# Where the maxima of the next step stand between the score tiles of an attention step

## The chip, the cores and the metric
One core of one Trainium2 chip runs the whole kernel. The metric is the device time of one execution in microseconds (us).

## The reference, cut to what matters
Four batches (b), each of 512 query tokens `x` and 1024 context tokens, all of width 256. One cross-attention layer of eight heads of width 64, then a feed-forward block of width 768 with quantized weights and activations:

```python
xn, ln = layer_norm(ctx, gamma_x, beta_x), layer_norm(latents, gamma_l, beta_l)
q = ln @ Wq; k_x, v_x = split(xn @ Wkv); k_l, v_l = split(ln @ Wkv)
k_x = rope_rotate_k(k_x)
k, v = concat(k_x, k_l), concat(v_x, v_l)          # 1024 + 512 keys
attn = softmax(q * scale @ k.T)
x = x + (attn @ v) @ Wo
x = x + ffn(layer_norm(x))
```

The softmax needs, for each query and head, the maximum over all 1536 keys before the exponentials.

## The kernel before, in words
The attention is 16 steps (`STEPS`), one for each batch and pair of heads; n is the step, p = n % 4 the pair. A step has three groups (`GROUPS`, g = 0, 1, 2) of four score tiles (`GT`). Score tile kt of a step is 128 keys by 512 queries for both heads, with keys on the partitions: four passes of two matmuls (line 478; high and low parts of keys and queries, and a fourth pass that subtracts the maximum of each query, out of `down`). ScalarE takes its exponential into one of six buffers `prob` (line 577). GpSimd adds up the exponentials (`add`, lines 926 and 929), and TensorE multiplies them by the values into bank `O` (line 490).

The maxima of step n + 1 are formed during step n: a unit of maxima is 128 queries against 512 keys, one pass of two matmuls with queries on the partitions (line 457), and VectorE reduces it (line 753). Units 4g to 4g + 3 belong to group g: they read the keys of chunk g, the query part of the unit, and in group 0 the keys `kh` that VectorE forms at the end of the group 2 before (`turned`, line 745), in group 1 those that it forms at the end of group 0.

The work of a group on TensorE is: the four score tiles with the units between them, then the jobs of the group (`phase_jobs`: keys and queries of the next steps, values, output products, layer norm transposes), then the four products with the values (`values`), and after group 2 the sums (`SUM`). ScalarE, VectorE, GpSimd and SyncE (which issues the DMAs that turn the keys, line 335) have their own lists in the same order.

What ties them together is the ring: three PSUM tiles of 1024 columns. Score tiles, units, and rows of jobs (two jobs share a row, one half each) take them in turn, in the order in which `place` lists them, which is TensorE's order. Whoever takes turn r waits until turn r - 3 has been read: a score tile by ScalarE, a unit by VectorE, a job by its readers (`free`, lines 376 to 387). One job in some groups has the bank `J0` of its own, outside the ring; in groups 2 it is the first job (if the last is no V job) or the last.

Below, T0 to T3 are the score tiles of a group and M0 to M3 its units. Before the change every group's order is T0, T1, M0, T2, M1, T3, M2, M3, then the jobs. So T2 waits for the exponential of T0, M1 for that of T1, T3 for maximum M0, M2 for the exponential of T2, M3 for maximum M1, and the first row of jobs for the exponential of T3. TensorE's list of a group is at lines 504 to 515, VectorE's at 840 to 850. The last step has no units.

Of the kernel before, what the change touches and what calls it, by code (L numbers as in the profile page):

```python
# [39 lines left out]
GT = KT // GROUPS  # L40
# [47 lines left out]
def phase_maxima(n, g):  # L88

    if n + 1 >= STEPS:  # L90
        return {}
    return {i: [4 * g + u for u in us] for i, us in ((1, [0]), (2, [1]), (3, [2, 3]))}


FIRST = [("LN", 0, 0, 0), ("LN", 0, 0, 1), ("Q", 0), ("LN", 0, 1, 0), ("LN", 0, 1, 1), ("K", 0, 2), ("MAX", 0, 0), ("K", 0, 0),
# [14 lines left out]
def place():  # L110
# [35 lines left out]
    for n in range(STEPS):  # L146
        for g in range(GROUPS):
            for i in range(GT):
                whole(("T", n, GT * g + i))
                for u in phase_maxima(n, g).get(i, []):  # L150
                    whole(("MAX", n + 1, u))
            ks = phase_jobs(n, g)
            jobs(ks, None if not g or not ks or (n, g) == (STEPS - 1, GROUPS - 1) else ks[-1] if g == 2 and ks[-1][0] == "V" else ks[0])
        job(("SUM", n), 0)
# [55 lines left out]
def build_attention(nc, shared, x, ctx_in, g_x, b_x, g_l, b_l, Wq, Wkv, Wo, Wg, Wu, Wd, cos, sin, eye):  # L210
    wgh, wgl, wdh, wdl, xs, fb, ident, early = shared
    with ExitStack() as st:
# [156 lines left out]
        def _(pe):  # L369
# [134 lines left out]
            for n in range(STEPS):  # L504
                for g in range(GROUPS):
                    for i in range(GT):
                        scores(n, GT * g + i)
                        for u in phase_maxima(n, g).get(i, []):
                            maximum(n + 1, u)
                    for k in phase_jobs(n, g):  # L510
                        job(k)
                    if (n, g) == (STEPS - 1, GROUPS - 1):
                        job(("SUM", n))
                    for i in range(GT):
                        values(n, GT * g + i)
                if n < STEPS - 1:
                    job(("SUM", n))
# [160 lines left out]
        def _(dve):  # L678
# [161 lines left out]
            for n in range(STEPS):  # L840
                b, p = divmod(n, PAIRS)
                for g in range(GROUPS):
                    for i in range(GT):
                        for u in phase_maxima(n, g).get(i, []):
                            maximum(n + 1, u)
                        if g == 1 and i == 2 and n:
                            low_out(n - 1)
                    jobs = phase_jobs(n, g)
                    for k in jobs:
                        job(k)  # L850
                    if g == 0 and n and p != 2:
                        norm_out(n - 1)
                    if b + 1 < B and (p, g) in STATS_AT and g:
                        stats(b + 1, STATS_AT[p, g])
                    if (n, g) in W_SCALE:
                        block_scales(W_SCALE[n, g])
                    if (n, g) in W_ROUND:
                        round_weights(W_ROUND[n, g])
                    for k in jobs:
                        if k[0] == "K" and k[2] < 2:  # L860
                            turned(k[1], k[2])
                    if (n, g) in TOKEN_STATS:
                        token_stats(TOKEN_STATS[n, g])
                    if g == 0 and n and p == 2:
                        norm_out(n - 1)
                    if b + 1 < B and (p, g) in STATS_AT and not g:
                        stats(b + 1, STATS_AT[p, g])
# [552 lines left out]
```

## Time and profile before

| | us |
|---|---|
| median of 3 runs | 929.11 |
| the runs | 926.85 to 929.6 |
| the profiled execution | 926.25 |
| its span, first to last instruction | 924.3 |
| TensorE busy | 817.0 |
| VectorE busy | 676.7 |
| GpSimd busy | 590.5 |
| ScalarE busy | 482.1 |

The span holds loading and the first maxima (to about 50 us), the 16 steps (to about 740 us) and the feed-forward block. PE stands for TensorE's matmuls, PEld for its weight loads, DVE for VectorE, ACT for ScalarE, POOL for GpSimd. Tiles are named by the program: `ring` is the PSUM ring, `mx` the maxima, `prob` the exponentials (two of their six buffers are part of `xs`), `early` and `rot` the keys before and after they are turned.

### The profile page before, as it was taken

The page shows a single profiled execution, that of the slowest core. Times are in us where ns is not written, and L with a number is a line of the kernel's source. Part 1 is how long each engine was busy: PE and PEld are TensorE (multiplying, and loading weights), DVE is VectorE, ACT ScalarE, POOL GpSimd, SP SyncE. Part 2 cuts the span into 40 slices and gives each one's busy share as a digit, 9 for nine tenths or more (in the row PEclk, how much of TensorE's full clock was granted, in tenths as well). Part 3 has the DMA queues.
Part 4 walks back from the last instruction along what each step waited for, and adds up shares of the span by engine and source line. Part 5 has one row for each costly group of instructions (what it writes and reads, how often), then busy time and mean ns, then how long its engine had stood idle before and what let it go on. Part 6 is the DMA issues. An engine that isn't in the chain of part 4 may idle for free. (4 is left out here: it accounts for less than half of the span.)

```text
span 924.3 us, 12924 instructions
## 1 busy us (share of the span) xinstructions
PE 817.0 (88%) x4779; PEld 529.6 (57%) x4779; DVE 676.7 (73%) x783; ACT 482.1 (52%) x688; POOL 590.5 (64%) x349
## 2 busy tenths in 40 slices
PE   7799998999999989999998999999889869962088
PEld 4555655566555555655655565655545558752088
DVE  6855868766777687758757786878877475699975
ACT  5354565635355655544555635354438434798650
POOL 3569877677778676778878586789887600251300
PEclk9899999999999999999999999999999979995589
DMA  8110000001000100010000002000010000000002
GB/s 275 35 58 12 13 12 13 12 12 60 9 25 1 24 0 23 13 58 12 12 12 12 13 12 80 12 12 13 15 43 1 1 1 1 0 1 0 0 25 68
DMA packets 19405, 23.19 MB, mean 25 GB/s; under 512 B 3600, under 2 KB 13968, under 8 KB 19344
## 3 DMA queue, kind: packets, MB, share of 16 engines
q1 hardware_dynamic: 18112, 22.29, 8.3%
q8 instruction: 40, 0.66, 0.3%
q10 hardware_dynamic: 1232, 0.07, 0.1%
q14 instruction: 21, 0.17, 0.1%
HBM read 11.87 MB, written 2.10 MB: 15 GB/s over the span
## 5 line engine op out<-in xcount | busy, mean ns | idle before, releaser
L753 DVE TENSOR_REDUCE mx<-ring 128x2 f32<-128x1024 f32 x192 | 229.2, 1220 | 117.7 <-PE ring L457 117.7
L929 POOL TENSOR_TENSOR acc<-acc,prob 128x1024 f32<-128x1024 f32 x96 | 230.5, 2401 | 34.9 <-ACT prob L577 22.4
L577 ACT ACTIVATE prob<-ring 128x1024 f32<-128x1024 f32 x128 | 127.3, 1023 | 131.9 <-PE ring L478 131.9
L929 POOL TENSOR_TENSOR acc<-acc,xs 128x1024 f32<-128x1024 f32 x47 | 115.1, 2449 | 5.8 <-POOL acc L929 2.5
L478 PE MATMUL ring<-qh,kh 64*128 64x512 f32 x384 | 91.1, 470 | 16.9 <-DVE mx L753 16.6
L577 ACT ACTIVATE xs<-ring 128x1024 f32<-128x1024 f32 x64 | 63.9, 1026 | 62.1 <-PE ring L478 62.1
L478 PEld LDWEIGHTS ring<-qh,kh 64*128 64x128 f32 x384 | 36.1, 184 | 87.3 <-issue 38.1
L457 PE MATMUL ring<-kh,qh 64*128 64x512 f32 x384 | 79.1, 433 | 2.3 <-ACT kh L551 1.2
L478 PE MATMUL ring<-qh,kl 64*128 64x512 f32 x384 | 76.6, 394 | 0.0
L478 PE MATMUL ring<-ql,kh 64*128 64x512 f32 x384 | 76.3, 393 | 0.0
L913 POOL TENSOR_TENSOR kcos<-kcos,rot 128x512 f32<-128x512 f32 x32 | 41.1, 1285 | 52.7 <-DVE kh L745 52.7
L910 POOL TENSOR_TENSOR rot<-rot,cs 128x512 f32<-128x512 f32 x32 | 41.1, 1285 | 41.9 <-DMA rot<-early 41.8
L490 PE MATMUL O<-prob,early 128*64 128x512 f32 x256 | 59.8, 598 | 0.0
L490 PE MATMUL O<-prob,vals 128*64 128x512 f32 x256 | 59.8, 598 | 0.0
L1212 POOL TENSOR_TENSOR f_G<-f_G,xs 128x2048 f32<-128x2048 f32 x3 | 13.8, 4597 | 67.2 <-DVE xs L1308 67.2
L457 PEld LDWEIGHTS ring<-kh,qh 64*128 64x128 f32 x384 | 36.8, 189 | 31.6 <-DVE mx L753 8.5
L373 PE MATMUL ring<-wgh,wdh 128*128 128x512 f32 x90 | 39.4, 438 | 14.1 <-ACT prob L577 6.1
L770 DVE RECIPROCAL rinv<-J 128x512 f32<-128x512 f32 x15 | 50.2, 3347 | 0.0
L926 POOL TENSOR_TENSOR acc<-prob 128x1024 f32<-128x1024 f32 x16 | 38.2, 2386 | 12.9 <-ACT prob L577 10.4
L555 ACT ACTIVATE early<-ring 128x512 f32<-128x512 f32 x29 | 17.3, 598 | 51.2 <-PE ring L373 51.2
L915 POOL TENSOR_TENSOR kl<-kcos,kh 128x512 fp32r<-128x512 f32 x32 | 41.3, 1291 | 2.5
L1104 PE MATMUL f_bank<-f_yh,wgh 128*128 128x512 f32 x96 | 38.4, 400 | 4.2 <-ACT early L1141 2.0
(257 smaller groups left out, 2007.5 us busy)
## 6 DMA issues: line engine op xcount, KB each, us to landing
rot<-early SPq DMA_DIRECT2D x128, 64.0 KB, 2.0
toks<-in_ctx SPq DMA_DIRECT2D x8, 512.0 KB, 5.0
out<-xs SPq DMA_DIRECT2D x8, 256.0 KB, 2.1
xs<-in_x SPq DMA_DIRECT2D x1, 1536.0 KB, 14.8
vals<-in_L_xattn_Wkv SPq DMA_DIRECT2D x2, 512.0 KB, 9.6
toks<-in_L_ffn_w_gate SPq DMA_DIRECT2D x1, 768.0 KB, 5.1
toks<-in_L_ffn_w_up SPq DMA_DIRECT2D x1, 768.0 KB, 7.8
cs<-in_L_ffn_w_down SPq DMA_DIRECT2D x1, 768.0 KB, 4.6
```

The costliest lines, as they stand in the source:

```text
L373: mm = pe.matmul(out, a(k), c(k), start=i == 0, stop=i == len(steps) - 1)
L457: mm = pe.matmul(M[:, h * 512:(h + 1) * 512], qh[n % 2][s, qt * 128:(qt + 1) * 128], kh[n % 2][s, c * 512:(c + 1) * 512], start=True, stop ...
L478: mm = pe.matmul(S[:, h * 512:(h + 1) * 512], a[s, cols], c[s, :], start=i == 0, stop=i == 3)
L490: mm = pe.matmul(O[64 * h:64 * h + 64, :], vals[p // 2][:, kt, p % 2 * 128 + 64 * h:][:, 0:64], prob[t % NP][:, h * 512:(h + 1) * 512], st ...
L577: nc.scalar.activation(prob[t % NP], ring[TURN["T", n, kt] % 3][:, :], ACT.Exp).then_inc(exp_done, 1)
L753: dve.tensor_reduce(mx[:, :, qt, c], M[:, :].rearrange("p (h k) -> p h k", h=2), AX.X, ALU.max).then_inc(max_done, 1)
L770: dve.reciprocal(rinv[:, :], J[BANK[k]]).then_inc(job_done[BANK[k]], 1)
L910: pool.tensor_tensor(rot[i], rot[i], sin_s[:, i * NQ:(i + 1) * NQ], ALU.mult).then_inc(sin_done[i], 1)
L913: pool.tensor_tensor(kcos[i], kcos[i], rot[i], ALU.add).then_inc(k_full[i], 1)
L915: pool.tensor_tensor(lo, kcos[i], hi.bitcast(F32), ALU.subtract).then_inc(k_lo[i], 1)
L929: pool.tensor_tensor(acc[:, :], acc[:, :], prob[t % NP], ALU.add).then_inc(add_done, KT - end if kt == end else 1)
L1104: mm = pe.matmul(o[:, :], a[:, (kt * 2 + g) * FF + ot * 128:][:, 0:128], c[:, kt * TOK + n * 512:][:, 0:512], start=i == 0, stop=i == len( ...
```

## The change
In groups 0 and 2 of a step, one unit follows each score tile: T0, M0, T1, M1, T2, M2, T3, M3, then the jobs. Group 1 keeps its order. So in groups 0 and 2 M1 waits for the exponential of T0, T2 for maximum M0, M2 for the exponential of T1, T3 for maximum M1, M3 for the exponential of T2, the first row of jobs for maximum M2 and the second for the exponential of T3.

```diff
@@ -89,7 +89,8 @@
 
     if n + 1 >= STEPS:
         return {}
-    return {i: [4 * g + u for u in us] for i, us in ((1, [0]), (2, [1]), (3, [2, 3]))}
+
+    return {i: [4 * g + u for u in us] for i, us in (((1, [0]), (2, [1]), (3, [2, 3])) if g == 1 else ((i, [i]) for i in range(GT)))}
```

## Rows read from the trace of the kernel before

**Rows 1.** The page: busy time and share of the span of each engine.
```profile
PE 817.0 (88%) x4779; PEld 529.6 (57%) x4779; DVE 676.7 (73%) x783; ACT 482.1 (52%) x688; POOL 590.5 (64%) x349
```

**Rows 2.** Waits of TensorE: line, waited for: us in total, times, longest us.
```profile
PE ring L478 <- DVE mx L753: 16.6, 10, 3.4
...
PE ring L373 <- ACT prob L577: 6.1, 15, 0.7
...
PE ring L373 <- ACT xs L577: 4.4, 11, 0.4
```

**Rows 3.** Timeline of TensorE, group 0 of step 7: start, us, what [idle before].
```profile
353.33 0.50 PE L478 MATMUL ring<-qh,kh 64*128 64x512 f32 x2
353.66 0.39 PE L478 MATMUL ring<-qh,kl 64*128 64x512 f32 x2
...
354.35 0.40 PE L478 MATMUL ring<-qh,kh 64*128 64x512 f32 x2
...
355.26 0.40 PE L457 MATMUL ring<-kh,qh 64*128 64x512 f32 x2
355.64 0.50 PE L478 MATMUL ring<-qh,kh 64*128 64x512 f32 x2
...
356.98 0.50 PE L478 MATMUL ring<-qh,kh 64*128 64x512 f32 x2
...
358.02 0.87 PE L457 MATMUL ring<-kh,qh 64*128 64x512 f32 x4
359.30 0.51 PE L373 MATMUL ring<-wgh,wdh 128*128 128x512 f32 x1 [0.41 <-ACT prob L577]
```

**Rows 4.** Timeline of ScalarE, the exponentials of that group.
```profile
354.56 1.94 ACT L577 ACTIVATE prob<-ring 128x1024 f32<-128x1024 f32 x2 [2.18 <-PE ring L478]
...
358.22 1.02 ACT L577 ACTIVATE prob<-ring 128x1024 f32<-128x1024 f32 x1 [0.31 <-PE ring L478]
```

**Rows 5.** Timeline of VectorE, the maxima of that group.
```profile
355.70 1.23 DVE L753 TENSOR_REDUCE mx<-ring 128x2 f32<-128x1024 f32 x1 [2.31 <-PE ring L457]
...
358.50 2.36 DVE L753 TENSOR_REDUCE mx<-ring 128x2 f32<-128x1024 f32 x2 [0.17 <-PE ring L457]
```

**Rows 6.** Timeline of TensorE, group 2 of step 6: last two units, first job.
```profile
343.39 0.89 PE L457 MATMUL ring<-kh,qh 64*128 64x512 f32 x4
344.20 0.50 PE L373 MATMUL J<-wgh,wdh 128*128 128x512 f32 x1
```

**Rows 7.** Timeline of TensorE, group 0 of step 0: M0 and the first job.
```profile
53.06 0.50 PE L457 MATMUL ring<-kh,qh 64*128 64x512 f32 x2 [0.48 <-DVE kh L745]
...
57.19 0.50 PE L373 MATMUL ring<-wgh,wdh 128*128 128x512 f32 x1 [0.65 <-ACT prob L577]
```

**Rows 8.** Timelines of VectorE and TensorE, starts of steps 13 and 14.
```profile
614.40 0.68 DVE L745 TENSOR_TENSOR kh<-kcos,rot 128x512 fp32r<-128x512 f32 x1
...
614.90 0.50 PE L478 MATMUL ring<-qh,kh 64*128 64x512 f32 x2
...
661.70 2.32 DVE L753 TENSOR_REDUCE mx<-ring 128x2 f32<-128x1024 f32 x2
...
662.95 0.50 PE L478 MATMUL ring<-qh,kh 64*128 64x512 f32 x2 [2.20 <-DVE mx L753]
...
665.31 0.80 PE L373 MATMUL ring<-wgh,wdh 128*128 128x512 f32 x1 [0.26 <-ACT prob L577]
```

**Rows 9.** Timelines of VectorE and GpSimd, end of group 0 of step 6.
```profile
320.06 1.52 DVE L711 TENSOR_TENSOR wgl<-fb,wgh 128x512 fp32r<-128x512 f32 x1 [2.08 <-ACT fb L546]
...
319.76 1.27 POOL L910 TENSOR_TENSOR rot<-rot,cs 128x512 f32<-128x512 f32 x1 [1.38 <-DMA rot<-early]
```

**Rows 10.** A wait in group 1 of step 6; stretches: us, busy, PEclk, DMA, GB/s.
```profile
329.57 0.80 PE L478 MATMUL ring<-qh,kh 64*128 64x512 f32 x2 [3.37 <-DVE mx L753]
...
330.00:333.00 3.00, 3.00 (x15) 1.98 (x14) 2.13 (x3) 1.02 (x1) 2.86 (x2) 0.52 0.00 0
353.30:359.30 6.00, 5.59 (x42) 3.53 (x41) 3.34 (x4) 4.00 (x4) 5.09 (x4) 1.00 0.00 0
```

## The prediction, made before the changed kernel ran
> **What bounds the kernel now.** I read the page first. TensorE is busy for 88% of the span and no other engine comes near it [rows 1], so in the sixteen steps time is won only where TensorE stands still. The view of TensorE's waits tells where. Of those that belong to the steps, two kinds repeat: 15 + 11 waits of a job's first matmul for an exponential of ScalarE (6.1 + 4.4 us, 0.40 each), and ten waits of a score tile for a maximum of VectorE (16.6 us, longest 3.4) [rows 2].
>
> The timeline of one group shows the first kind; I count from the start of score tile T0 at 353.33 [rows 3]. A tile whose weights stood ready in time takes 0.91 (T1, 1.02 to 1.93), one that starts after a wait 1.04 (T3, 356.98 to 358.02): its first pair of matmuls holds TensorE for 0.33 rather than 0.23, as T0's does (353.33 to 353.66) [rows 3]. A pair for a maximum takes 0.23 as well, 0.34 after a wait. ScalarE starts T0's exponential 1.23 after T0's start (354.56) and one takes about 1.02 [rows 4]; VectorE starts a maximum 0.44 after its pair (355.26 to 355.70) and takes 1.23, so it ends at 356.93, and T3, which waits for that ring slot, starts 0.05 later [rows 3, 5]. T3's exponential ends at 359.24 [rows 4]; the first job, which takes T3's slot, starts at 359.30, that is at **5.97**, although TensorE had nothing to do for 0.41 [rows 3]. So the end of the group hangs on T0, T1, M0, its maximum, T3 and T3's exponential, and it is T3's lateness, not the exponential's length, that costs.
>
> **The change, part by part.** Nothing is added or taken away: the same pairs, maxima, exponentials and jobs. ScalarE's, VectorE's, GpSimd's and SyncE's instructions keep their order (VectorE takes units 0 to 3 in turn, and between them does other work only in group 1). No DMA and no job passes anything; the number of ring turns in a group stays eight, so the jobs keep their slots. Only TensorE's order changes, and with it which turn each tile waits for.
>
> Group 0 or 2 after the change, from T0 = 0, with the durations above:
> - M0 comes at 1.03, T1 at 1.26. Maximum M0: 1.03 + 0.44 = 1.47 to 2.70.
> - M1 takes T0's slot: the exponential ends at 1.23 + 1.02 = 2.25, so M1 starts at about 2.31, and its maximum runs from 2.31 + 0.44 + 0.11 (a start after a wait) = 2.86 to 4.09.
> - T2 takes M0's slot: 2.70 + 0.05 = 2.75. M2 takes T1's slot, whose exponential is over at 1.26 + 1.12 + 1.02 = 3.40, so it follows T2 at 2.75 + 1.04 = 3.79; its maximum runs from 4.23 to 5.46.
> - T3 takes M1's slot: 4.09 + 0.05 = 4.14, to 5.18; M3 follows (T2's exponential is over at 2.75 + 1.23 + 1.02 = 5.00), to 5.41.
> - The first job takes M2's slot: 5.46 + 0.05 = **5.51**. T3's exponential now ends at 4.14 + 2.25 = 6.39; it holds the slot of the second row of jobs, which starts no sooner than a job of six passes after 5.51 (6 x 0.23, 6.9).
>
> So 5.97 - 5.51 = **0.46 us per group**. Both ends: M2's weights might not be in before T2 ends, which costs 0.11 at the step that decides, 0.35; and TensorE's own order could not be done before 5.41, which gives 0.56. I take 0.46, since M2's wait is over 0.39 before its turn.
>
> How many groups: the 26 waits [rows 2] are one for each group 0 of steps 0 to 14 and for eleven groups 2. In the other four groups 2 the first job has bank J0 and follows M3 without a wait for the ring [rows 6]; there M3 ends at 5.41, as it does now within 0.1, and I count nothing. Two groups 0 go the other way:
> - Step 0: M0 starts at 53.06, after 0.48 of waiting for keys that VectorE had only just formed [rows 7]. T1, which ran ahead of this wait, comes behind it. From M0 at 53.06: T1 at 53.40, maximum M0 to 54.83, T2 at 54.88, M2 at 55.92, its maximum to 57.59, the job at 57.64 instead of 57.19 [rows 7]: 0.45 lost.
> - Step 14: VectorE comes late, and T3 waits 2.20 for maximum M0, which starts at 661.70 [rows 8]. After the change T2 waits for it. If VectorE comes no sooner, the job starts 0.05 + 1.04 + 0.44 + 1.23 + 0.05 = 2.81 after the maximum's end (662.93), at 665.74 instead of 665.31 [rows 8]: 0.43 lost, and the 0.46 of the group before with it, 0.89. The bounds are 0 and twice that.
>
> The sum: 24 x 0.46 - 0.45 - 0.89 = **9.7 us**. What keeps it: behind the job start TensorE shows no other wait of the steps beside group 1's. Group 1's code is untouched, and its waits stay only if VectorE's work moves up with TensorE's; it does where it is itself released by a job, as in the third step of a batch, where the subtraction at 320.06 had waited 2.08 for ScalarE, and GpSimd's product at 319.76 waited 1.38 for the turned keys' DMA [rows 9], both of which follow the jobs. GpSimd's first sum of a group starts some 0.2 later after T0 (T1's exponential ends at 3.40, not 3.17), which that 1.38 covers; without it the keys would be late in group 1.
>
> The profiled execution took 926.25 (924.3 of span and 1.95 around it), 2.86 below the median of the runs. The sum gives 916.6 from that one, 919.4 from the median; the mean of all four times is 927.95. I say **919.0**.
>
> **The rivals.**
> *Group 1 takes it back.* If VectorE's work does not move up, each of the eight groups 1 that wait for a maximum (the ten of [rows 2] less one each in group 0 of steps 0 and 14) waits 0.46 longer: 8 x 0.46 = 3.7, about 922.7. Against: both waits in rows 9. 7%.
> *The wait only changes its name.* If the two maxima on the new path (M0's, M2's) were each released 0.23 later than in rows 5, the job would start at 5.97 again: about 928. For: every link now runs through VectorE, and ScalarE reads the same memory beside it. Against: it does so today, at 1.23. 4%.
> *Slower: T2 finds VectorE late.* The place is T2 behind maximum M0. It decides from the point where VectorE comes free later than 1.47 after T0; past 1.47 + 0.46 = 1.93 the group loses. Were all 24 groups like step 14, at 0.43 each, that is 10.3 us lost, 939. For: T0 comes up to 0.46 sooner, and VectorE need not. Against: in step 13, whose VectorE is held up by the weights' rounding, it forms the keys by 615.08, 0.18 after T0 at 614.90 [rows 8]; 0.46 more is 0.64, and M0 needs them at 1.03. 3%.
> *Slower clock.* Beside waits of 3.4 us the granted clock of the next stretch is 0.52, the lower of the two levels (1.2 GHz); in a changed group with its 0.41 wait it is 1.00 [rows 10]. The change turns one wait into four shorter ones (before M1, T2, T3 and the job, 0.14, 0.10, 0.12 and 0.10). If each such group had 3 us at half clock, 24 x 1.5 = 36 us would be lost, 955. 1%.
> The Trainium skill (Perfetto Trace Analysis, section Matmul Optimizations) speaks against the change here: TensorE's power is scaled by its utilization, so matmuls should run back to back in batches. By that rule the scattered waits would cost clock; the trace, with 1.00 beside waits of this size, does not bear it out.
> The other way, one slow stretch that follows a group 1 could fall away: 1.7 us each; 1%.
>
> **How the numbers follow.** Forecast 84%, rivals as given. Range: 24 x 0.35 to 24 x 0.56 is 8.4 to 13.4; the two losing groups take 0.6 to 2.2; a slow stretch more or less is 1.7. So 4.5 to 14.5 off 929.11: 914.6 to 924.6, which holds the first rival too. A measurement of this kernel tells some 0.3%, 2.8 us: faster 0.92 (forecast, first rival, fallen slow stretch), same 0.04, slower 0.04.
>
> **What would show it.** Right: the first job of a group 0 at about 5.5 after T0, its wait (now for a maximum) near 0.1; T2 at 2.75, T3 at 4.14; the 26 waits of 0.40 for ScalarE gone and small ones for VectorE in their place; group 1 as before. Wrong: the job at 5.9 or later, T2 waiting for more than 0.2 in most groups, longer waits in group 1, or a granted clock below 1.00 in the changed groups.

## The result, and the profile after

The changed kernel took **919.05 us** (median of 4 runs, 917.55 to 920.81), the kernel before 929.36 (926.85 to 929.89): ratio 0.9906, 95% interval 0.9885 to 0.9927. A second set on another occasion gave 920.25 against 927.49, 0.992 (0.9897 to 0.9943). The profiled execution took 919.02, span 917.2; against the profiled one of before (924.3), which lay below its median, that is 7.1 less. Line numbers behind the edit are one higher.

The page's busy times, and TensorE's waits, of the changed kernel:

```profile
PE 815.2 (89%) x4779; PEld 530.8 (58%) x4779; DVE 689.6 (75%) x783; ACT 485.7 (53%) x688; POOL 590.4 (64%) x349
```

```profile
PE ring L479 <- DVE mx L754: 18.1, 11, 3.4
...
PE ring L374 <- DVE ol L778: 2.3, 3, 1.0
PE ring L458 <- DVE kh L746: 2.1, 2, 1.4
PE J L445 <- DVE wgl L741: 2.1, 1, 2.1
```

The work is the same (VectorE's 12.9 us more come from the same 783 instructions); the 15 + 11 waits of a job for an exponential [rows 2] are gone from the list, and no other wait has taken their place in number. Four waits of the steps have grown by 0.5 us or more: of a score tile for a maximum (L754, 18.1 us in 11 from 16.6 in 10), of an output product for `ol`, the low part of the attention's output that VectorE forms (L778, 2.3 us in three from 1.8 in two), for keys (L746, 1.4 us in step 0) and for a subtraction at the end of step 14 (L741). The list leaves out the shortest waits, those of 0.1.

TensorE's timeline of group 0 of step 7, the group of [rows 3]:

```profile
349.16 0.50 PE L479 MATMUL ring<-qh,kh 64*128 64x512 f32 x2
...
350.19 0.39 PE L458 MATMUL ring<-kh,qh 64*128 64x512 f32 x2
350.43 0.39 PE L479 MATMUL ring<-qh,kh 64*128 64x512 f32 x2
...
351.48 0.49 PE L458 MATMUL ring<-kh,qh 64*128 64x512 f32 x2
351.91 0.50 PE L479 MATMUL ring<-qh,kh 64*128 64x512 f32 x2
...
352.96 0.40 PE L458 MATMUL ring<-kh,qh 64*128 64x512 f32 x2
353.30 0.51 PE L479 MATMUL ring<-qh,kh 64*128 64x512 f32 x2
...
354.35 0.40 PE L458 MATMUL ring<-kh,qh 64*128 64x512 f32 x2
354.68 0.50 PE L374 MATMUL ring<-wgh,wdh 128*128 128x512 f32 x1
```

Counted from T0: M0 1.03, T1 1.27, M1 2.32, T2 2.75, M2 3.80, T3 4.14, M3 5.19, first job 5.52. The prediction had 1.03, 1.26, 2.31, 2.75, 3.79, 4.14, 5.18 and 5.51. The maxima of that group on VectorE, and the granted clock of the group and of the stretch behind the long wait in step 6 (columns as in [rows 10]):

```profile
350.63 1.23 DVE L754 TENSOR_REDUCE mx<-ring 128x2 f32<-128x1024 f32 x1 [1.42 <-PE ring L458]
352.02 1.23 DVE L754 TENSOR_REDUCE mx<-ring 128x2 f32<-128x1024 f32 x1 [0.16 <-PE ring L458]
353.40 1.23 DVE L754 TENSOR_REDUCE mx<-ring 128x2 f32<-128x1024 f32 x1 [0.16 <-PE ring L458]
354.79 1.23 DVE L754 TENSOR_REDUCE mx<-ring 128x2 f32<-128x1024 f32 x1 [0.17 <-PE ring L458]
```

```profile
349.20:354.70 5.50, 5.50 (x43) 3.50 (x41) 3.69 (x4) 3.23 (x4) 4.57 (x3) 1.00 0.00 0
325.40:328.40 3.00, 2.79 (x12) 1.84 (x12) 2.13 (x4) 1.27 (x2) 2.86 (x2) 0.50 0.00 0
```

The reader should see that the maxima now start 1.38 to 1.39 apart, where two of them ran back to back at the end [rows 5]; the third, 353.40 to 354.63, releases the job at 354.68.

Where the 7.1 us between the two profiled executions lie. Each figure is the time from a group's T0 to the next group's T0, before minus after, from TensorE's timelines:

| part | gain, us | forecast |
|---|---|---|
| groups 0 of steps 1 to 13 | 6.13 | 5.98 (13 x 0.46) |
| eleven groups 2 whose first job is in the ring | 4.82 | 5.06 (11 x 0.46) |
| the other three groups 2 of steps 0 to 13 | 0.05 | 0 |
| group 0 of step 0 | -0.44 | -0.45 |
| groups 1 of steps 0 to 13 | -2.30 | 0 |
| step 14 | -0.51 | -0.89 |
| ahead of the first T0, step 15 | 0.40 | 0 |
| behind the last group's T0 (feed-forward) | -1.05 | 0 |
| sum | 7.10 | 9.7 |

Of the -2.30 in groups 1, step 10 has 1.43: its long wait for VectorE is as long as before (3.43 against 3.41), but the slow stretch behind it lasts twice as long. Step 13 has 0.47 and step 5 has 0.41, both waits for VectorE (for `ol` in step 13, for a maximum in step 5). The -0.51 of step 14 is no measure of the order alone: before the change two slow stretches lie in that step, after it one, which runs on into step 15. The -1.05 in the feed-forward block goes with 5.8 us more at half clock there (68.3 against 62.4), and no part of the change runs in that block.

### The profile page after: what moved, and what is told of

It is laid out like the page before. It is cut to its first block and busy times, and to the rows that moved or that the text cites. A ratio compares the mean times of both kernels' runs of the same rounds, so it can differ in the third digit from the quotient of the medians.

```text
span 917.2 us, 12924 instructions
## 1 busy us (share of the span) xinstructions
PE 815.2 (89%) x4779; PEld 530.8 (58%) x4779; DVE 689.6 (75%) x783; ACT 485.7 (53%) x688; POOL 590.4 (64%) x349
## 5 line engine op out<-in xcount | busy, mean ns | idle before, releaser
L754 DVE TENSOR_REDUCE mx<-ring 128x2 f32<-128x1024 f32 x192 | 231.9, 1221 | 93.7 <-PE ring L458 90.9
L578 ACT ACTIVATE prob<-ring 128x1024 f32<-128x1024 f32 x128 | 130.7, 1025 | 145.2 <-PE ring L479 141.2
L479 PE MATMUL ring<-qh,kh 64*128 64x512 f32 x384 | 91.0, 469 | 18.2 <-DVE mx L754 18.1
L479 PEld LDWEIGHTS ring<-ql,kh 64*128 64x128 f32 x384 | 36.8, 187 | 8.2
```

Source lines behind the costliest of these rows:

```text
L479: mm = pe.matmul(S[:, h * 512:(h + 1) * 512], a[s, cols], c[s, :], start=i == 0, stop=i == 3)
L578: nc.scalar.activation(prob[t % NP], ring[TURN["T", n, kt] % 3][:, :], ACT.Exp).then_inc(exp_done, 1)
L754: dve.tensor_reduce(mx[:, :, qt, c], M[:, :].rearrange("p (h k) -> p h k", h=2), AX.X, ALU.max).then_inc(max_done, 1)
```

## The experiments

Each diff is cut to the expression that it changes. Ratios are to the kernel before, timed beside the run; a run with one execution has no interval.

**Each group alone.** Group 0 only (the run g0only), then group 2 only (g2only):

```diff
-(((1, [0]), (2, [1]), (3, [2, 3])) if g == 1 else ((i, [i]) for i in range(GT)))
+(((1, [0]), (2, [1]), (3, [2, 3])) if g else ((i, [i]) for i in range(GT)))
```
```diff
+(((i, [i]) for i in range(GT)) if g == 2 else ((1, [0]), (2, [1]), (3, [2, 3])))
```

> The new order in group 0 only, group 2 as before. If the gain is 0.46 in each group whose first job had waited for an exponential, and each group's gain stands by itself: 13 groups 0 gain 6.0, step 0 loses 0.45, step 14 0.2 to 0.4, so 5.2 less than before, 0.9944 of it; the jobs of groups 0 start at 5.5 after T0, those of groups 2 still at 6.0. If the two groups need each other (VectorE's work of the group behind does not move up, and group 1 takes the gain of group 0 back): groups 1 wait up to 0.46 longer, and 2 or less is left of it.

> The new order in group 2 only, group 0 as before. By the first theory 11 groups gain 0.48 each, 5.3 less than before (0.9943), less 0.5 if VectorE stays where it is before step 14; the jobs of groups 2 start at 5.5, of groups 0 at 5.97, and the 0.45 of step 0 is not lost. The two halves then add up to the whole change. If what group 2 gains is taken back at the start of the next group 0 (T3 waiting longer for VectorE there), under 2.

Measured: g2only 0.9941 (0.9921 to 0.9961), as the first theory had it; its eleven groups gained 4.83 and their jobs started at 5.53. g0only gave 0.9986 (0.9972 to 0.9999; 12 runs), a miss: 1.3 us where 5.2 were expected. Yet its thirteen groups gained 6.06 and their jobs started at 5.51. TensorE's timeline of step 0 and the stretches there show one part of what ate the rest:

```profile
51.20 0.50 PE L479 MATMUL ring<-down,onesr 64*128 64x512 f32 x2 [0.36 <-ACT down L626]
53.10 0.80 PE L458 MATMUL ring<-kh,qh 64*128 64x512 f32 x2 [1.40 <-DVE kh L746]
...
58.79 0.50 PE L374 MATMUL ring<-wgh,wdh 128*128 128x512 f32 x1
```

```profile
50.00:53.00 3.00, 1.33 (x8) 0.54 (x8) 1.29 (x2) 2.99 (x8) 0.00 (x0) 1.00 0.02 7
53.00:56.40 3.40, 3.30 (x16) 2.91 (x18) 1.56 (x2) 0.78 (x2) 2.55 (x2) 0.52 0.00 0
```

TensorE has nothing to do for 0.36, as before (0.37), and then, with T1 behind M0, for 1.40 (it was 0.48, [rows 7]), is busy 1.33 of 3.00 us, and the granted clock of the next stretch is 0.52, the lower level (1.2 GHz). The job starts 8.92 after T0 instead of 7.36: 1.56 lost, not 0.45. Step 14 lost 1.66 and the groups 1 lost 1.95 in this profile, 1.30 of it in step 10.

**The same without steps 0 and 14** (g0late), made after that miss:

```diff
+(((i, [i]) for i in range(GT)) if g == 0 and n not in (0, 14) else ((1, [0]), (2, [1]), (3, [2, 3])))
```

> The new order in groups 0 of steps 1 to 13 only, group 2 and steps 0 and 14 as before. The run with group 0 alone gained 0.14% where 0.56% was expected, though its groups started their jobs 0.46 sooner. If steps 0 and 14 and the clock behind them ate the rest: 5 to 6 us less than before, 0.994 to 0.9955. If it is taken back in group 1 or behind step 14: 0.997 to 0.999 again.

Measured: 0.9943 (0.9922 to 0.9964). So group 0's gain stands by itself, and what g0only lacked (0.43%, some 4 us) came with the new order in steps 0 and 14, where its profile shows 3.2 lost with the clock's part. Groups 1 do not set the two runs apart: they lost 1.95 in the profile of g0only and 3.59 in that of g0late. With g2only the two halves, 0.57% and 0.59%, add up to 1.16%; the run with both, and with steps 0 and 14 left in the old order, is the next one.

**The losing groups in the old order** (spare, one execution; spare_timed, the same kernel timed in six, beside the changed kernel once more, the run again):

```diff
-((1, [0]), (2, [1]), (3, [2, 3])) if g == 1 else
+((1, [0]), (2, [1]), (3, [2, 3])) if g == 1 or (n, g) in ((0, 0), (14, 0)) else
```

> The changed kernel with groups 0 of steps 0 and 14 in the old order. Step 0's job starts 0.45 sooner after T0 (7.36 instead of 7.80), step 14's some 0.4 sooner (8.1 instead of 8.54); 0.9 in all, less than one run tells. If the late VectorE of step 14 costs the same in either order, only 0.45.

> The changed kernel once more, beside the next two on one chip: 0.9906 of the kernel before, within 0.002.

> The changed kernel with groups 0 of steps 0 and 14 in the old order, timed. If in these two groups the new order only costs (0.45 in step 0, and up to 1.1 more where a slow stretch of the clock follows the wait for the keys there, as in the run with group 0 alone): 0.5 to 2 us less than the changed kernel, 0.9885 to 0.990. If their cost is regained later, since the end of step 14 waits for VectorE either way: the same as the changed kernel.

In spare (915.26 against 926.12) step 0's job started at 7.37, as expected, but step 14's at 8.97 and not 8.1: a slow stretch fell on it there; in the profile of spare_timed it is 8.09. Timed: 917.83, 0.9890 (0.9864 to 0.9917), that is 1.10%, beside 920.25, 0.992 (0.9897 to 0.9943), for the changed kernel. The stretches of step 0, first of the changed kernel in that set, then of spare_timed:

```profile
50.30:53.50 3.20, 1.44 (x11) 0.67 (x10) 1.29 (x2) 3.10 (x8) 0.07 (x1) 1.00 0.00 0
53.50:56.90 3.40, 3.40 (x18) 3.15 (x20) 2.09 (x2) 1.02 (x1) 2.60 (x3) 0.58 0.03 7
```

```profile
49.80:53.40 3.60, 2.75 (x21) 1.73 (x22) 1.29 (x2) 3.59 (x9) 0.47 (x1) 1.00 0.01 3
53.40:56.80 3.40, 2.93 (x24) 1.87 (x20) 2.90 (x3) 2.20 (x3) 3.32 (x3) 1.00 0.03 5
```

This time the changed kernel too had the slow stretch (job at 8.92). It shows in four of the six profiles taken with M0 ahead of T1 in step 0, and in none of the seven with the old order there. The version with the two exceptions is 2.4 us lower by medians; the intervals overlap, so that it is faster than the changed kernel is likely and not settled by the times.

**Only the first unit moved** (part), one execution, 925.59 against 926.12:

```diff
-((i, [i]) for i in range(GT))
+((0, [0]), (2, [1]), (3, [2, 3]))
```

> In groups 0 and 2 only the first unit moves: T0, M0, T1, T2, M1, T3, M2, M3. The job's slot is T3's again, as before the change. If what costs is that T3 and its exponential stand late in front of the job: T3 starts at about 3.56, its exponential ends at 5.8, the job starts at 5.8 to 5.9, so a quarter of the gain (0.1 to 0.15 of 0.46). If it is the early M0 that brings the gain: 5.6 or less.

TensorE's timeline, group 0 of step 7:

```profile
351.98 0.50 PE L479 MATMUL ring<-qh,kh 64*128 64x512 f32 x2
...
355.56 0.40 PE L479 MATMUL ring<-qh,kh 64*128 64x512 f32 x2
...
357.78 0.50 PE L374 MATMUL ring<-wgh,wdh 128*128 128x512 f32 x1 [0.24 <-ACT prob L578]
```

T3 starts at 3.58 and the job at 5.80, still waiting for the exponential. So 0.17 of 0.46 come from moving M0 (a little more than expected); the rest needs the job's slot to be a unit's instead of T3's. The job hung on T3's exponential.

**Halved maxima** (half_a of the changed kernel, 907.88; half_b of the kernel before, 920.08; one execution each, against 926.12):

```diff
+keys = M[:, :].rearrange("p (h k) -> p h k", h=2)[:, :, 0:256 if n and u // QT != 1 else 512]
-dve.tensor_reduce(mx[:, :, qt, c], M[:, :].rearrange("p (h k) -> p h k", h=2), AX.X, ALU.max)
+dve.tensor_reduce(mx[:, :, qt, c], keys, AX.X, ALU.max)
```

> The changed kernel with maxima over the first half of each unit's keys only, in groups 0 and 2 of the units for steps 1 to 15 (the other half of the keys is left out of those maxima); VectorE takes about 0.7 instead of 1.23. If the path is T0, M0, its maximum, T2, M2, its maximum, job: T2 starts when M1 is through (2.65 instead of 2.75), T3 at 3.9, the first job at about 5.2 instead of 5.51. If TensorE's order sets the job's start, it stays at 5.4 to 5.5.

> The kernel before with the same halved maxima (the other half of the keys is left out of those maxima). If its job hangs on T3 and T3's exponential and not on a maximum that ends late: the job starts at 5.87 to 5.97, so the same cut that gives the changed kernel 0.3 gives this one 0.1 or nothing. If the maxima are what limits this order too: 5.6 or less.

Group 0 of step 7 on TensorE, half_a and then half_b:

```profile
345.50 0.50 PE L479 MATMUL ring<-qh,kh 64*128 64x512 f32 x2
...
350.36 0.51 PE L458 MATMUL ring<-kh,qh 64*128 64x512 f32 x2
350.80 0.50 PE L374 MATMUL ring<-wgh,wdh 128*128 128x512 f32 x1
```

```profile
350.56 0.50 PE L478 MATMUL ring<-qh,kh 64*128 64x512 f32 x2
...
354.16 0.40 PE L478 MATMUL ring<-qh,kh 64*128 64x512 f32 x2
...
356.37 0.50 PE L373 MATMUL ring<-wgh,wdh 128*128 128x512 f32 x1 [0.43 <-ACT prob L577]
```

half_a: the job at 5.30, 0.22 sooner, where 0.3 was expected: the maxima are on the path, but under them, 0.1 higher than I had it, lies TensorE's order behind M3, which waits for T2's exponential (M3 at 4.86). half_b: 5.81, 0.16 sooner, more than the 0.1 expected. The pair did not tell the orders apart as meant: in the old order too T3 waited for maximum M0 by a hair, and with that wait gone T3 also loses no time to a start after a wait. The wait for the exponential stays, at 0.43.

**The new order in group 1 as well** (allg):

```diff
-((1, [0]), (2, [1]), (3, [2, 3])) if g == 1 else ((i, [i]) for i in range(GT))
+((i, [i]) for i in range(GT))
```

> The new order in all three groups. Group 1 mostly opens with a job in its own bank, which had no wait for the ring, so nothing is to be had there (job at 5.5 either way). Where VectorE comes late to group 1 (3.1 after T0 in the second step of a batch, 6.0 in the third), T2 instead of T3 stands behind maximum M0: about 0.9 lost in the second steps and about 1.2 in the third, some 8 us in all beside the changed kernel: 927, near the kernel before. The rival, that maxima spread evenly are better wherever they stand: group 1 gains too, 915 or less.

Measured: 933.64, 1.0073 (1.0056 to 1.0090), slower than the kernel before. The direction was right; the loss against the changed kernel is about 1.6%, not 8 us but some 15. TensorE's timeline of group 1 of step 5:

```profile
286.02 0.50 PE L479 MATMUL ring<-qh,kh 64*128 64x512 f32 x2 [1.43 <-DVE mx L754]
```

The wait for VectorE now stands before T2, with T2, M2, T3 and M3 still to come; that group took 13.95 where it took 12.51 before, and group 1 of step 6 18.60 where it took 16.22, with longer slow stretches of the clock (6.8 us instead of the 3.4 of the kernel before in steps 6, 10 and 14). These are the sizes I had missed.

**A unit ahead of T0** (ahead), where VectorE is free early enough:

```diff
+first = (g == 2 and n < 11) or (g == 0 and n % 2 == 0 and 0 < n < 14)
+((1, [0]), (2, [1]), (3, [2, 3])) if g == 1 or (n, g) in ((0, 0), (14, 0)) else
+    ((-1, [0]), (0, [1]), (1, [2]), (3, [3])) if first else ((i, [i]) for i in range(GT))
```

(The three loops over the tiles take the units under -1 ahead of T0.)

> Groups 2 of steps 0 to 10 and groups 0 of steps 2, 4, 6, 8, 10, 12, where VectorE is free before T0: M0, T0, M1, T1, M2, T2, T3, M3; groups 0 of steps 0 and 14 in the old order; the others as in the changed kernel. If the group hangs on maxima and their ring slots: M0 from 0 to 0.3, its maximum over at 1.7, T1 at 1.75, M2 at 2.8 behind it, T2 after the maximum of M1, T3 after that of M2, and the first job now waits only for T2's exponential: about 5.3 after M0's start, 0.2 less than in the changed kernel; 14 such groups with a ring wait give 3, steps 0 and 14 0.6 to 0.9: 915.5. If TensorE's own order bounds the group (5.2 to 5.4 for these eight units of work with their restarts): nothing beyond steps 0 and 14, 918.

```profile
303.82 0.50 PE L463 MATMUL ring<-kh,qh 64*128 64x512 f32 x2
...
309.00 0.39 PE L463 MATMUL ring<-kh,qh 64*128 64x512 f32 x2
309.32 0.50 PE L379 MATMUL ring<-wgh,wdh 128*128 128x512 f32 x1
```

Measured: 917.06, 0.9891 (0.9875 to 0.9908). From M0 the job starts at 5.50 in group 0 of step 6, as it does from T0 in the changed kernel (5.52): TensorE's order bounds these groups, and the ratio is that of spare_timed, which differs from the changed kernel only in steps 0 and 14.

## Why the prediction was right, point by point

- **The bound.** The job's wait for T3's exponential was the cost: it is gone, the group's later half moved up by as much, and moving M0 alone brought only 0.17.
- **0.46 per group.** Measured: jobs at 5.51 (groups 0) and 5.53 (groups 2) on average, from 5.98 and 6.01: 0.46 and 0.48. The range of 0.35 to 0.56 was not needed; T2, T3 and M2 stand within 0.01 of where the recurrence put them. One link has less weight than the prediction gave it: in group 2 of step 6, whose first job has its own bank and waits for no maximum, the job starts at 5.51 too, so maximum M2 costs some 0.02 at most and TensorE's own order gives 5.5, not the 5.41 that the upper end of the range rested on.
- **24 groups.** 6.13 + 4.82 = 10.95 against 11.04.
- **Step 0.** 0.44 in this profile against 0.45, but this was luck: in four of six profiles it was some 1.1 more, where the lower clock followed the longer wait. This is the step that was mis-sized.
- **Step 14.** TensorE's timeline: T2 waits for maximum M0 and the job follows 2.77 behind it, where 2.76 (2.81 from the maximum's end) was worked out; but VectorE came 0.17 sooner after T0 and not 0.46 later, so the job came 0.23 later after T0 and not 0.89.

```profile
654.40 0.50 PE L479 MATMUL ring<-qh,kh 64*128 64x512 f32 x2 [2.96 <-DVE mx L754]
...
657.17 0.50 PE L374 MATMUL ring<-wgh,wdh 128*128 128x512 f32 x1
```

- **Group 1 takes it back.** Given 7%, with the eight groups that wait for a maximum. Of these only the one of step 5 waits longer by more than 0.1, and not in every profile (0.91 instead of 0.49 in the first one, as before in the second). Two others lost, and by another wait: the output product's wait for `ol`. Step 13 lost 0.45 to 0.49 in every profile with whole maxima, the new order in its group 0 and the old one in group 1, and step 8 lost 0.97 in the second profile of the changed kernel, and as much in spare, spare_timed and g0late. In step 13 VectorE's work moved up with TensorE's and GpSimd's did not, and `ol`, which starts under a sum of GpSimd there, ended 0.55 after that sum, in these profiles as in all the others. Step 13 on VectorE, GpSimd (POOL) and TensorE, the changed kernel:

```profile
625.46 2.64 DVE L778 TENSOR_TENSOR ol<-osum,oh 128x512 fp32r<-128x512 f32 x1
625.16 2.39 POOL L930 TENSOR_TENSOR acc<-acc,xs 128x1024 f32<-128x1024 f32 x1
628.25 0.35 PE L374 MATMUL ring<-woh,oh 128*128 128x256 f32 x1 [0.54 <-DVE ol L778]
```

 The kernel before:

```profile
633.82 2.17 DVE L777 TENSOR_TENSOR ol<-osum,oh 128x512 fp32r<-128x512 f32 x1
633.04 2.40 POOL L929 TENSOR_TENSOR acc<-acc,xs 128x1024 f32<-128x1024 f32 x1
636.13 0.36 PE L373 MATMUL ring<-woh,oh 128*128 128x256 f32 x1
```

 In both kernels `ol` ends 0.55 after GpSimd's sum (628.10 after 627.55; 635.99 after 635.44); counted from T0 of the group that is now 7.61 instead of 7.14, and the output product waits for it. The product ahead of it (L774) is held in the same way, 1.66 us instead of 1.19, and the keys come late; but that costs nothing, for the first job starts at 5.53, as before (5.54). GpSimd reaches its product with the turned keys 13.02 after T0 of group 0, where it was 13.03, so it did not use the 0.46. The prediction had named this case ("without it the keys would be late in group 1") and counted no group of this kind. No run changed GpSimd's work.
- **The other rivals.** Each maximum still takes 1.23, so the wait did not only change its name; that rival's time should have read about 930, 919.0 with the 11.0 not gained, instead of 928. T2 finds VectorE late in step 14 (2.96 in group 0, 0.15 in group 2) and by 0.16 in step 0, and nowhere else.
- **The clock.** In groups 0 and 2 of steps 1 to 13 it stayed at 1.00 in both profiles of the changed kernel, so the scattered waits of 0.1 cost none there. The Trainium skill's rule against them (Perfetto Trace Analysis, section Matmul Optimizations) does not bite at this size; in step 0, where the waits are 0.36 and 1.40, the trace agrees with it in four of six profiles. Over whole executions the clock did fall: its mean was 0.946 to 0.951 in the six runs of the changed kernel in the second set and 0.950 to 0.956 in the twelve of the kernel before. So a part of what the groups gained probably went to the clock; how much, and whether the order is the reason outside step 0, stays open (in the run ahead it was 0.949 to 0.955).
- **The end of step 14.** When TensorE is early there, the sums wait 2.1 for VectorE's weight parts where they waited 0.58, so part of what was won ends there. In the second profile of the changed kernel, where group 1 of that step took 16.5 us as before and not 15.0, they waited 0.8. This I had not named.
- **The sum.** 9.7 forecast; 10.3 and 7.2 by the medians of the two sets, 7.1 between the two profiles. The groups gained what was forecast; two terms that I had put at nothing took a part of it away again, groups 1 (2.30 and 3.19 in the two profiles) and the slow stretches of the clock that move from run to run (steps 0, 2 and 10, feed-forward). Two of the prediction's signs of being wrong did show, in single groups: longer waits in groups 1, and a clock below 1.00 in changed groups of steps 0 and 14. So the mechanism was right for the groups that carry the gain, and that 919.05 came out where 919.0 was said is luck.

## What to carry to other kernels

When several producers take turns in a short ring, write down for every turn who releases the turn three back, and follow the recurrence with durations from one group: it gave every start of an undisturbed group to 0.01 us. Where work waits for a late consumer of the last tile of a burst, letting a short unit own that slot removes the wait without touching the consumer (a faster consumer was not tried). Look for the exceptions, the groups whose inputs are only just ready: there the same order puts more work behind the wait, and the lower clock may follow it, as in four of the six profiles of step 0. And ask of every engine, not of the bottleneck alone, whether its work moves up: GpSimd's did not in step 13, and held VectorE with it.

## What the runs showed of the hardware that was not expected

- A wait of 1.40 us, with 0.36 of waiting 1.5 us ahead of it (TensorE busy 1.33 of 3.00 us), was followed by a granted clock of 0.52 in g0only; in the changed kernel's first profile the same waits (0.38 and 1.39, TensorE busy 1.23 of 3.00 us) were not. So the same code loses 0.44 or 1.54 there.
- The wait of 3.4 us in step 10 was followed by a slow stretch of 3.4 us in the kernel before and of 6.8 us in the changed one. In half_b, in the old order, it was 6.8 us in step 2, none in step 6 and 3.4 us in step 10. Step 10 (1.43) and the feed-forward block, with 62.4 against 68.3 us at half clock (1.05), are about what separates the two profiles from the sum, and no edit of these two places was made.
- `ol` takes 0.68 us when it starts before GpSimd's sum and up to 2.9 when it starts under one. In step 8 0.1 us decides: the kernel before had it start 0.06 ahead of the sum, and the sum took 2.88; the second profile of the changed kernel had it 0.04 behind, the sum took 2.38, and the output product waited 0.78:

```profile
416.90 0.68 DVE L777 TENSOR_TENSOR ol<-osum,oh 128x512 fp32r<-128x512 f32 x1
416.96 2.88 POOL L929 TENSOR_TENSOR acc<-acc,xs 128x1024 f32<-128x1024 f32 x1
```

```profile
413.30 2.89 DVE L778 TENSOR_TENSOR ol<-osum,oh 128x512 fp32r<-128x512 f32 x1
413.26 2.38 POOL L930 TENSOR_TENSOR acc<-acc,xs 128x1024 f32<-128x1024 f32 x1
416.34 0.35 PE L374 MATMUL ring<-woh,oh 128*128 128x256 f32 x1 [0.78 <-DVE ol L778]
```
